# Graph attention passes: a round's flagged scores sent to their nodes in f32 instead of as three bf16 parts

## The edit

The flagged scores of a round are written straight into `sent`, which is now f32 with `heads` + 1 columns for each chunk (5 and 2) instead of bf16 with 3 `heads` + 1 (13 and 4). The split into three bf16 parts after it is gone, with its drains. `send` multiplies with the f32 one-hots, and VectorE copies the received scores in place of adding three parts up. The one-hots themselves are made as before. The running maxima are still split in three.

```diff
-    W1, rows, w, NR = D // heads + 1, RING * U * heads, 3 * heads + 1, NG // RING
+    W1, rows, w, NR = D // heads + 1, RING * U * heads, heads + 1, NG // RING
...
-        sent, present, found = sb("_sent", [P, 3, G, w], BF16), sb("_present", [P, G]), sb("_found", [P, heads, G])
-        flagged, rest, reached = sb("_flagged", [P, G, heads]), sb("_rest", [P, G, heads]), sb("_reached", [P, U, heads])
+        sent, present, found = sb("_sent", [P, 3, G, w]), sb("_present", [P, G]), sb("_found", [P, heads, G])
+        rest, reached = sb("_rest", [P, G, heads]), sb("_reached", [P, U, heads])
...
-                        mm = pe.matmul(results[:, c * w:(c + 1) * w], hot_h[:, k * RING + q, u, :], sent[:, k, c, :],
+                        mm = pe.matmul(results[:, c * w:(c + 1) * w], hot[:, k * RING + q, u, :], sent[:, k, c, :],
                                        start=True, stop=True)
...
-                        dve.tensor_tensor(flagged[:, :, :], scores_back.rearrange("p (g h) -> p g h", g=G),
+                        dve.tensor_tensor(sent[:, k, :, 0:heads], scores_back.rearrange("p (g h) -> p g h", g=G),
                                           flags.unsqueeze(2).broadcast_to([P, G, heads]), ALU.mult)
-                        dve.tensor_copy(sent[:, k, :, 3 * heads], flags)
+                        dve.tensor_copy(sent[:, k, :, heads], flags)
...
-                        dve.tensor_scalar(present[:, :], res[:, :, 3 * heads], BIG, -BIG, ALU.mult, ALU.add)
-                        dve.tensor_reduce(found[:, :, :], res[:, :, 0:3 * heads].rearrange("p g (k h) -> p h g k", k=3), AX, ALU.add)
+                        dve.tensor_scalar(present[:, :], res[:, :, heads], BIG, -BIG, ALU.mult, ALU.add)
+                        dve.tensor_copy(found[:, :, :], res[:, :, 0:heads].rearrange("p g h -> p h g"))
...
                     if q == 0 and rounding:
-                        split_in_three(dve, [sent[:, k, :, n * heads:(n + 1) * heads] for n in range(3)], flagged[:, :, :],
-                                       rest[:, :, :])
-                        dve.drain().then_inc(s_flag, 1)
+                        dve.sem_inc(s_flag, 1)
```

## The computation

```python
def _gat_conv(x, src, dst, W, a_src, a_dst, bias, heads, ch, concat):
    h = (x @ W).reshape(n, heads, ch)
    alpha_s = jnp.einsum('nhc,hc->nh', h, a_src)
    alpha_d = jnp.einsum('nhc,hc->nh', h, a_dst)
    e = jax.nn.leaky_relu(alpha_s[src] + alpha_d[dst], NEG_SLOPE)
    m = jax.ops.segment_max(e, dst, num_segments=n)
    m = jnp.where(jnp.isfinite(m), m, 0.0)
    ex = jnp.exp(e - m[dst])
    denom = jax.ops.segment_sum(ex, dst, num_segments=n)
    alpha = ex / (denom[dst] + EPS)
    out = jax.ops.segment_sum(h[src] * alpha[:, :, None], dst, num_segments=n)
...
h = _gat_conv(x, src, dst, W1, a_src1, a_dst1, b1, HEADS, HID, concat=True)
h = jax.nn.elu(h)
out = _gat_conv(h, src, dst, W2, a_src2, a_dst2, b2, 1, OUT_DIM, concat=False)
```

## Where the time went without the edit

| what | value |
|---|---|
| median of 3 runs | 9212.5 us (9209.71 to 9215.22) |
| the profiled execution | 9209.38 us, span 9207.9 us |
| TensorE matmul busy, weight loads busy, over the span | 6813.9 us (74%), 5186.9 us (56%) |
| VectorE, ScalarE, GpSimd busy, over the span | 5045.2 us, 3115.5 us, 4366.0 us |
| first attention pass (sends from 5416.3 to 6521.9 us) | granted TensorE clock 0.50 to 0.51 |
| second attention pass (sends from 6697.6 to 7788.4 us) | granted TensorE clock 0.50 |
| 5700 to 6000 us, inside the first pass | TensorE busy 223.19 us, VectorE 188.62, ScalarE 201.11, GpSimd 215.09 |

### One profiled run, no edit

The page is one execution under the profiler, slowest core; times in us unless marked ns, Lnnn a source line. Parts: engine busy times, 40 slices in busy tenths (PEclk is TensorE's granted clock), DMA queues, the critical chain, the costliest instruction groups (busy, mean ns, idle before and its releaser), DMA issues. The chain is left out here.

```text
span 9207.9 us, 154901 instructions
## 1 busy us (share of the span) xinstructions
PE 6813.9 (74%) x40123; PEld 5186.9 (56%) x40123; DVE 5045.2 (55%) x17600; ACT 3115.5 (34%) x8262; POOL 4366.0 (47%) x4441
## 2 busy tenths in 40 slices
PE   6437777699461999999999947777467776577775
PEld 5137767577340555555555535555355555277775
DVE  5557777566655444444443356666645555644444
ACT  1024444488330000000000046666266665033332
POOL 1567777477774000000000047777177775077775
PEclk9986566799775999999999955555555555865555
DMA  3569888433101555555555422222322223211113
GB/s 107 85 163 281 279 280 279 104 88 86 28 1 35 183 186 183 183 188 182 185 185 183 161 47 53 52 51 52 36 54 53 52 52 47 114 49 52 52 53 49
DMA packets 584728, 1047.90 MB, mean 114 GB/s; under 512 B 168420, under 2 KB 413524, under 8 KB 549074
## 3 DMA queue, kind: packets, MB, share of 16 engines
q1 hardware_dynamic: 397602, 742.43, 24.8%
q0 software_dynamic: 155168, 284.37, 12.6%
q10 hardware_dynamic: 31248, 13.00, 0.8%
HBM read 851.64 MB, written 187.79 MB: 113 GB/s over the span
## 5 line engine op out<-in xcount | busy, mean ns | idle before, releaser
L1804 PE MATMUL ps_o<-hop_parts,hop_adj 128*128 128x384 bf16 x12985 | 2164.3, 327 | 227.9 <-DVEq L1838 227.9
L1804 PEld LDWEIGHTS ps_o<-hop_parts,hop_adj 128*128 128x128 bf16 x12985 | 1274.2, 98 | 1078.5 <-DVEq L1838 216.0
L1002 POOL TENSOR_TENSOR ln_l_rstd<-ln_l_var,minus_half 128x50 f32<-128x50 f32 x4 | 33.5, 8365 | 2542.9 <-DVE ln_l_var L986 2542.8
L2007 POOL DMA_INDIRECT g2p_got<-table_g,src_idx x832 | 826.3, 993 | 441.5 <-issue 218.3
L1452 POOL DMA_INDIRECT r_got<-table_r,rel_idx x832 | 812.8, 977 | 437.6 <-issue 222.7
L2007 POOL DMA_INDIRECT g1p_got<-table_g,src_idx x832 | 802.6, 965 | 387.4 <-issue 211.2
L725 POOL DMA_INDIRECT adj_dram<-t_val,t_idx x782 | 834.2, 1067 | 292.9 <-issue 251.4
L1056 POOL DMA_INDIRECT a_got<-table_vq,src_idx x832 | 810.8, 974 | 339.3 <-issue 235.5
L948 ACT COPY g1w_t<-ps_t 128x512 f32<-128x512 f32 x5 | 2.9, 586 | 2568.5 <-PE ps_t L932 2568.5
L2150 DVE TENSOR_TENSOR gat_sums<-gat_sums,ps_o 128x132 f32 (+1 forms) x1560 | 453.7, 291 | 483.6 <-issue 335.3
L1842 DVE TENSOR_REDUCE hop_total<-ps_o 128x128 f32<-128x384 f32 x265 | 147.6, 557 | 898.2 <-PE ps_o L1813 777.7
(11 more groups left out here) (508 smaller groups left out, 14077.0 us busy)
## 6 DMA issues: line engine op xcount, KB each, us to landing
hop_adj<-adj_dram SPq DMA_DIRECT2D x265, 1568.0 KB, 6.8
adj_dram<-zeros SPq DMA_DIRECT2D x53, 1568.0 KB
acc<-key_dram SPq DMA_DIRECT2D x208, 256.0 KB, 4.3
rows_dram<-a_got SPq DMA_DIRECT2D x208, 256.0 KB, 4.2
v_rows<-rows_dram SPq DMA_DIRECT2D x208, 256.0 KB
table_r<-rel_o SPq DMA_DIRECT2D x50, 512.0 KB, 2.6
a_got<-table_vq,src_idx POOLq DMA_INDIRECT x832
g1p_got<-table_g,src_idx POOLq DMA_INDIRECT x832
```

Of the source, the lines that this page charges most:

```text
L1804: last = pe.matmul(bank(at), adj[slot][:, s * P:(s + 1) * P], rows(hop, s), start=(s == 0), stop=(s == TILES - 1 and extra))
L2007: pool.indirect_dma_start(got[:, j % STEPS, u, :], None, table, bass.IndirectOffsetOnAxis(ap=m.src_idx[:, c:c + 1], axis=0)).then_inc(s_ga ...
```

## Measured

Change in run time: +1.7%.

The changed kernel takes 9368.3 us, median of five runs (9362.3 to 9376.8); the kernel before takes 9215.2 us in the runs beside it (9209.7 to 9217.9). The ratio is 1.0170 with a 95% interval of 1.0156 to 1.0183. The change costs 153 us.

What follows compares the result with a forecast made beforehand. The prediction took TensorE to set the pace in the two attention passes. From 9212.5 us, it added 290 us for dearer sends and took off 20 us for VectorE's dropped operations: 9482 us, range 9390 to 9590 us.

Steps and rivals of the forecast that it cites:

- The price of the sends: TensorE's f32 sends in both attention passes: 3.14 us for eight against 0.42 us in bf16, 565 us more over 104 rounds.
- The clock: TensorE in the two attention passes: a granted clock of 0.50; the f32 price came from a clock near 0.51.
- Step q=1: First sending step of a round: 2.7 us more TensorE work, partly taken by the 1.15 us one-hot wait, leaving 1.6 us.
- Step q=2: Second sending step: 0.9 us left after the 1.83 us one-hot wait; later maxima make it an estimated 1.2 us.
- VectorE's split: Four VectorE operations and drains dropped, some 1.3 us a round, counted as slack with at most 20 us of gain.
- The way to the other side: Rival: VectorE sets the pace, TensorE's waits absorb the sends, 1.3 us times 104 come off, about 9080 us; faster 0.03.
- The sum: Both sending steps add 2.8 us a round, or 290 us; less 20 us for VectorE, the time is 9482 us.

## Afterwards

### Why the prediction of the direction was right and its size too large

**The cause of the slower time.** A round sends its flagged scores in two steps, eight chunks in step q=1 and eight in q=2. The kernel got slower because TensorE's sends of the flagged scores, in f32, take 3.27 us for eight chunks where the bf16 ones take 0.26 to 0.42 us. With the changed kernel's layout and no split, but the sends in bf16 (one part of each score alone), it took 9204.8 us against 9206.8 us for the kernel before; with them in f32 it takes 9368.3 us. The sends' type alone makes 163.5 us (157 us when each is taken against the kernel before in its own series).

**The price of the sends: right.** The prediction took 3.14 us for eight chunks from the same kind of send in the first layer; 3.27 us was measured. Added were 2.85 us and 3.01 us in the two steps of a round, where 2.7 us was forecast: some 610 us of TensorE work over 104 rounds, against 565 us.

**The clock: right.** Both passes ran at a granted clock of 0.50, the 1.2 GHz level, before and after.

**Step q=1: the step that failed.** The prediction took TensorE's visible wait for ScalarE's one-hots, 1.15 us, as all the slack of this step, and forecast that the step gets 1.6 us longer. It got 0.57 us longer. The slack was 2.28 us: the transposes came 1.35 us sooner after the first products, of which 1.15 us was the visible wait; two stretches behind the transposes got 0.40 us shorter in sum; the spreading of scores, which had taken 0.64 us to the next matmul, took 0.11 us. The last two, 0.93 us, stood in the profile as TensorE's busy time: the four small matmuls that spread the scores were "busy" for 0.60 us in q=1 of the kernel before and for 0.25 us in its q=2. The 0.53 us were not TensorE's own work but came from VectorE's split: with the split left out and the sends in bf16, TensorE went from the sends to the first products in 0.37 us and not in 1.06, and waited 1.83 us for the one-hots and not 1.15. So that wait alone was already 0.68 us longer than the one the prediction read, once the change took the split away; with f32 sends behind the split the gap was 0.11 us as well.

The runs bear the sizes out. With f32 sends in this step alone and bf16 ones in q=2, the kernel took 9263.8 us, 59.0 us over the one with bf16 sends in both and no split, or 0.57 us a round. The kernel before with thirteen times the bf16 sends in this step, 2.54 us of added work, took 9274.4 us, 63 us more: 1.89 us of it was absorbed there, again more than the visible wait.

**Step q=2: right.** Forecast were 0.9 us of TensorE's own work beyond its wait for the one-hots, and 1.2 us in all, because VectorE gets the scores later and the multiplication with the maxima waits for it. The 1.2 us were an estimate. It measured 1.13 us in a round of the first pass, and 104.5 us over both passes (9368.3 against 9263.8 us with the sends of q=2 in bf16), 1.0 us a round. The 3.01 us of added sends found 2.04 us of slack ahead of the transposes, 1.83 us of it the wait for the one-hots, so 0.97 us of the cost is TensorE's own work. The maxima add the rest: VectorE now waits for the sends before it reads them, 67.4 us in the first pass, and TensorE waits 0.69 us for the maxima in the round shown, where it waited 0.55 us. The whole cost of this step is told by the traces; no run took VectorE's wait away by itself.

**VectorE's split: right in its worth, not in its reason.** The prediction gave at most 20 us to the four operations and their drains, as they lie where TensorE is still busy with the step before. Put back beside the f32 sends, the kernel took 9376.4 us against 9368.3 us, with overlapping ranges; taken away with bf16 sends it took 9204.8 us against 9206.8 us. The split was not all behind TensorE's work, though: its last operation ended 0.29 us ahead of the first send, and with it TensorE's way to the first products was 0.69 us longer. That is some 72 us over 104 rounds, and it cost nothing only because the wait for the one-hots took it up. The way to the other side, about 9080 us with VectorE setting the pace, didn't happen.

**The sum.** Forecast were 2.8 us a round; 0.57 + 1.13 - 0.13 = 1.57 us were measured, the 0.13 us being what the rest of the round got shorter. Most of the difference is the 1.6 - 0.57 = 1.03 us of step q=1, some 107 us over 104 rounds: 9482 - 107 = 9375 us, near the 9368 us measured.

### What to carry to other kernels

For a small matmul behind a weight load, price the instruction and not the columns: eight bf16 sends of 5 columns took 0.26 us as eight of 13 did, and f32 was dearer by 3.0 us for eight. When work is put ahead of a wait, the slack isn't only the wait that the profile names: compare the same short group at its different places in the program, here 0.60 us in one step and 0.25 us in the next for four matmuls, look for a flag that comes just ahead of the longer one, and count the difference too. When that flag comes sooner, as without VectorE's split here, look at which wait ends last: the 0.69 us gained went into the wait for ScalarE, and the time stayed.

### What the runs showed of the hardware that was not expected

- 104 bf16 sends in a row, each with a 128-column weight load and 13 columns streamed, took 2.96 us, 28 ns each, though each is listed with a duration of about 173 ns. Sixteen f32 instructions took 3.27 us, 204 ns each, and a send needs two: 409 ns, fourteen times as much. An estimate of 66 ns for a bf16 send, from the span of eight overlapping weight loads, had been more than twice too high. The Trainium skill, in "TensorE: Matmul & The Clock Gate", section "Weight-path perf modes — Fast Weight Load (FWL) and DoubleRow", says that a faster way to load weights is on by itself for 128 weights of a type other than FP32, with about 2x measured. The direction agrees; the runs here can't part the load from the rest of the instruction, and their whole ratio is larger.
- The spreading of scores, four small matmuls whose operands lie at places read from a table, took 0.64 us to the next matmul behind 8 bf16 sends that follow VectorE's split and 0.51 us behind 104 of them. It took 0.11 us behind 8 bf16 sends without the split, behind 8 bf16 sends in the next step, where the flag has long been there, and behind 16 f32 instructions with or without the split. A likely reading is that TensorE's sequencer stands at the flag until just ahead of the sends and so has no lead on the short instructions behind them, and that the 3.27 us of f32 instructions give it that lead back. No run moved the flag by itself, and what the sequencer does in the gap is not shown.
